# A decoder layer's last cross-attention step and its tail, put into a new order

**Trace summary.** How to read it: one execution, slowest core, us unless ns; L and a number is a source line. 1 busy time by engine, 2 the same in 40 slices (tenths; PEclk the granted TensorE clock), 3 DMA queues, 4 the chain that set the end, 5 groups by cost and what they waited for, 6 DMA issues and landing times.

```text
span 556.3 us, 14224 instructions
## 1 busy us (share of the span) xinstructions
PE 514.7 (93%) x5238; PEld 462.6 (83%) x5238; DVE 383.4 (69%) x821; ACT 364.4 (66%) x1148; POOL 249.9 (45%) x246
## 2 busy tenths in 40 slices
PE   7778999999999999999999999999999999997875
PEld 7667878887889798888899899899899899876764
DVE  5678789888963656689776576577667675663654
ACT  4165667566665697976785786796596677676431
POOL 3675685668553232221561461371372354243420
PEclk9989999999999999999999999999999999998988
DMA  8401101110110130000000000000020000000001
GB/s 280 141 2 39 39 3 39 38 38 0 41 58 2 40 132 2 2 21 1 2 21 2 1 20 2 1 19 0 0 75 0 19 1 0 19 2 1 19 1 38
DMA packets 11148, 16.13 MB, mean 29 GB/s; under 512 B 736, under 2 KB 9184, under 8 KB 11104
## 3 DMA queue, kind: packets, MB, share of 16 engines
q1 hardware_dynamic: 11104, 15.54, 8.6%
HBM read 13.44 MB, written 2.10 MB: 28 GB/s over the span
## 4 chain that ended last, share of the span: by engine, by line
PE 63%; POOL 11%; DVE 10%; issue 9%; ACT 4%; DMA 1%; SPq 0%; POOLq 0%; DVEq 0%; ACTq 0%
PE ps_p L372 9%; PE ps_p L373 7%; PE ps_p L374 7%; PE ps_o L396 6%; PE ps_s L506 5%; POOL ropec L1444 5%; PE ps_t L407 4%; ACT prob L810 3%; PE ps_x L372 3%; PE ps_x L374 3%; PE ps_x L373 3%; POOL prob L1437 3%; PE ps_p L522 3%; PE ps_p L523 2%; PE ps_p L531 2%
## 5 line engine op out<-in xcount | busy, mean ns | idle before, releaser
L810 ACT ACTIVATE prob<-prob,mx 128x128 f32<-128x128 f32 x384 | 148.8, 391 | 45.0 <-DVE mx L1108 45.0
L1437 POOL TENSOR_TENSOR prob<-prob,rc 128x512 f32<-128x512 f32 x96 | 99.3, 1040 | 121.8 <-DVE rc L1124 115.6
L810 ACT ACTIVATION_READ_ACCUMULATOR prob<-prob,mx 128x1 f32 x384 | 72.7, 189 | 0.0
L1108 DVE TENSOR_REDUCE mx<-prob 128x4 f32<-128x512 f32 x96 | 65.8, 687 | 3.2
L798 ACT ACTIVATE probT<-ps_t 128x512 f32<-128x512 f32 x96 | 51.8, 591 | 15.3 <-PE ps_t L407 14.9
L1444 POOL TENSOR_TENSOR ropec<-ropec,ropes 128x256 f32<-128x256 f32 x64 | 47.2, 760 | 6.0 <-DVE ropes L1145 6.0
L1104 DVE TENSOR_TENSOR prob<-ps_s,mask_c 128x512 f32<-128x512 f32 x64 | 43.8, 684 | 7.5 <-PE ps_s L506 7.5
L1510 POOL TENSOR_TENSOR grstd<-gvareps,neghalf 128x1 f32<-128x1 f32 x16 | 8.9, 554 | 88.6 <-DVE gvareps L1309 88.6
L1128 DVE TENSOR_TENSOR ol<-ps_o,oh 128x512 fp32r<-128x512 f32 x48 | 32.7, 682 | 18.9 <-ACT oh L798 18.9
L1124 DVE RECIPROCAL rc<-sm 128x4 f32<-128x4 f32 x96 | 16.4, 173 | 40.9 <-ACT prob L810 40.6
L372 PE MATMUL ps_p<-xh,w1h 128*128 128x256 f32 x128 | 38.0, 297 | 4.5 <-DVE ropes L1145 3.4
(11 more groups left out here) (154 smaller groups left out, 1709.5 us busy)
## 6 DMA issues: line engine op xcount, KB each, us to landing
stage<-wx SPq DMA_DIRECT2D x8, 512.0 KB, 3.4
craw<-ctxT SPq DMA_DIRECT2D x8, 256.0 KB, 2.7
out<-x_sb SPq DMA_DIRECT2D x8, 256.0 KB, 2.1
x_sb<-x SPq DMA_DIRECT2D x1, 1536.0 KB, 11.3
w1raw<-wqkv SPq DMA_DIRECT2D x2, 512.0 KB, 6.9
fraw<-wfcT SPq DMA_DIRECT2D x1, 1024.0 KB, 5.0
fraw<-wprojT SPq DMA_DIRECT2D x1, 1024.0 KB, 7.6
x_sb<-x SPq DMA_DIRECT2D x2, 256.0 KB, 4.7
```

What stands on the lines that cost most here:

```text
L810: last = nc.scalar.activation(p, p, ACT.Exp, bias=mx[:, t % 4, h:h + 1], accum_out=sm[:, t % 4, h:h + 1])
L1108: nc.vector.tensor_reduce(mx[:, t % 4, :], four(prob[:, t % 4, :]), AX_X, ALU.max, negate=True).then_inc(ph.maxed, 1)
L1437: tt(p, p, bcast(rc[:, t % 4, :], P), ALU.mult).then_inc(ph.normed, 1)
```

**Old kernel.**

- time, median of 3 runs: 558.39 us (558.27 to 558.52)
- profiled execution, its own time: 558.12 us
- span of the profile: 556.3 us
- TensorE busy: 514.7 us, 93% of the span
- VectorE busy: 383.4 us, 69%
- ScalarE busy: 364.4 us, 66%
- GpSimd busy: 249.9 us, 45%
- mean granted TensorE clock: 0.988

**Reference program.**

```python
# x, ctx: (16, 128, 256) float32
x = x + self_attention(layernorm(x))          # 8 heads of 64, rope, causal window of 64
x = x + cross_attention(layernorm(x), ctx)    # 16 heads of 64, causal
h = gelu(layernorm(x) @ ternary(W_fc).T)      # 256 -> 1024
x = x + (layernorm(h) * ln_w + ln_b) @ ternary(W_proj).T   # 1024 -> 256
```

**Patch.** The last step (i = G-1 = 7) and all behind it are written out in a new order on all four engines. In the new part z is pair 7, m pair 6 and mo pair 5. Pair 7's norm, its gelu product and everything up to the output product go row by row (`Z` has semaphores of its own for that). Score banks `ps_s`, transpose banks `ps_t`, `ps_x` and `ps_o` take gelu products, transposes and outputs, and pair 7's gelu gets two buffers of its own, laid over `q_t`, whose last reader is this step's last scores. The output is stored for pairs 0 to 6 as before, then row by row.

```diff
+        gz = [sb("gz0", [P, F], at=r_q), sb("gz1", [P, F], at=r_q + 4096)]
+        Z = FfnPhase(sem, norm_f, "z", 4)
+        late = [ps_x, ps_t[0]]
+        z_bank = [ps_t[1], ps_x]
+        def g_of(m, b):
+            return gz[b] if isinstance(m, int) and m == G - 1 else g[b]
...
 # TensorE (c_fc, c_tr take banks=, and wait on Z for pair z)
-            b_step(G - 1, None, G - 2, G - 3)
-            av_waits(X, G - 1, 3)
-            av(X, G - 1, 3, vB)
-            mo, m = G - 2, G - 1
-            c_tr(mo, 0, (C.g_ready, 4 * mo + 3), (C.g_ready, 4 * mo + 4))
-            b_out(G - 1, 1)
-            c_tr(mo, 1, (C.hl_ready, 4 * mo + 1), (C.hl_ready, 4 * mo + 2))
-            pe.wait_ge(X.resid_done, G)
-            ln_transposes(C, m)
-            c_out(mo, 0, ps_s[0])
-            c_fc(m, 0, C.hl_ready, 4 * mo + 3)
-            c_fc(m, 1, C.g_ready, 4 * m + 1)
-            c_out(mo, 1, ps_s[0])
-            c_tr(m, 0, (C.g_ready, 4 * m + 3), (C.g_ready, 4 * m + 4))
-            c_out(m, 0, ps_s[1])
-            c_tr(m, 1, (C.hl_ready, 4 * m + 1), (C.hl_ready, 4 * m + 2))
-            c_out(m, 1, ps_s[1])
+            i, z, m, mo = G - 1, G - 1, G - 2, G - 3
+            b_group(i, 0)
+            b_s(i, 2)
+            b_v(i, 1, 0)
+            b_out(i - 1, 1)
+            b_v(i, 1, 1)
+            b_group(i, 1)
+            b_s(i, 3)
+            c_tr(mo, 0, (X.v_ready, 4 * i + 3), (X.v_ready, 4 * i + 4))
+            pe.wait_ge(X.resid_done, i)
+            ln_transposes(C, m)
+            b_group(i, 2)
+            c_fc(m, 0, X.masked, T2 * G - 1, ps_s)
+            c_tr(mo, 1, (C.hl_ready, 4 * mo + 1), (C.hl_ready, 4 * mo + 2))
+            b_group(i, 3)
+            b_out(i, 0)
+            av_waits(X, i, 3)
+            av(X, i, 3, vB)
+            c_fc(m, 1, C.hl_ready, 4 * mo + 3)
+            z_ln(0)
+            pe.wait_ge(Z.resid_done, 1)
+            b_out(i, 1)
+            c_fc(z, 0, C.g_ready, 4 * m + 1, ps_s)
+            c_tr(m, 0, (C.g_ready, 4 * m + 3), (C.g_ready, 4 * m + 4))
+            z_ln(1)
+            c_out(mo, 0, ps_t[1])
+            c_fc(z, 1, C.g_ready, 4 * z + 1, ps_s)
+            c_tr(m, 1, (Z.resid_done, 2), (Z.xl_ready, 2), banks=late)
+            c_out(mo, 1, ps_t[1])
+            c_out(m, 0, ps_o)
+            c_tr(z, 0, (C.hl_ready, 4 * m + 1), (C.hl_ready, 4 * m + 2))
+            c_out(m, 1, ps_o)
+            c_tr(z, 1, (C.g_ready, 4 * z + 3), (C.g_ready, 4 * z + 4), banks=ps_s)
+            pe.wait_ge(C.resid_done, mo + 1)
+            c_out(z, 0, z_bank[0])
+            c_out(z, 1, z_bank[1])
...
 # ScalarE, the second part of its new order
+            c_hi(mo, 0)
+            x_hi(C, m)
+            exp(X, i, 6)
+            exp(X, i, 7)
+            o_hi(X, i, 1)
+            pt_copy(X, i, 2)
+            table_for(ACT.Gelu)
+            c_gelu(m, 0, ps_s)
+            o_hi(X, i, 2)
+            pt_copy(X, i, 3)
+            c_hi(mo, 1)
+            o_hi(X, i, 3)
+            c_gelu(m, 1)
+            z_hi(0)
+            c_gelu(z, 0, ps_s)
+            z_hi(1)
+            c_hi(m, 0)
+            c_gelu(z, 1, ps_s)
+            c_hi(m, 1, late)
+            c_hi(z, 0)
+            c_hi(z, 1, ps_s)
...
 # VectorE, the second half of its new order
+            mask_max(X, i, 7)
+            x_lo(C, m)
             h_lo(mo, 0)
+            recip(X, i, 6)
+            recip(X, i, 7)
+            o_lo(X, i, 1)
+            g_stats(m, 0)
+            o_lo(X, i, 2)
             h_lo(mo, 1)
+            z_resid(0)
+            z_stats(0)
+            o_lo(X, i, 3)
+            z_norm(0)
+            g_norm(m, 0)
+            z_lo(0)
+            g_stats(m, 1)
+            z_resid(1)
+            z_stats(1)
+            z_norm(1)
+            g_norm(m, 1)
+            z_lo(1)
+            g_stats(z, 0)
+            h_lo(m, 0)
+            g_norm(z, 0)
+            z_weight(0)
+            g_stats(z, 1)
+            ffn_resid(mo, ps_t[1])
+            h_lo(m, 1, late)
+            g_norm(z, 1)
+            z_weight(1)
+            h_lo(z, 0)
+            ffn_resid(m, ps_o)
+            h_lo(z, 1, ps_s)
+            z_out(0)
+            z_out(1)
```

More of the change, by code:

```diff
@@ L358, in _ @@
             out_v = out_d.rearrange("(b t) d -> t b d", t=T)
-            with sp.Fori(0, G) as i:
+            with sp.Fori(0, G - 1) as i:
                 sp.wait_ge(C.resid_done, i + 1)
                 sp.dma_start(out_v[:, bass.ds(NB * i, NB), :], x_sb[:, bass.ds(NB * i, NB), :]).then_inc(st_out, 16)
-            sp.wait_ge(st_out, 16 * G)
+            for b in range(NB):
+                row = NB * (G - 1) + b
+                sp.wait_ge(Z.resid_done, NB + b + 1)
+                sp.dma_start(out_v[:, row:row + 1, :], x_sb[:, row:row + 1, :]).then_inc(st_out, 16)
+            sp.wait_ge(st_out, 16 * (G - 1 + NB))
         @block.tensor
@@ L512, in b_out, with c_fc @@
                             lambda j: wx(1, 6 + j // 4, j % 4 * D, j % 4 * D + D), I2 // P, ps_x)
-            def c_fc(m, b, freed, count):
-                pe.wait_ge(C.xl_ready, m + 1)
+            def c_fc(m, b, freed, count, banks=ps_p):
+                if isinstance(m, int) and m == G - 1:
+                    pe.wait_ge(Z.xl_ready, b + 1)
+                else:
+                    pe.wait_ge(C.xl_ready, m + 1)
                 for s in range(2):
@@ L521, in c_fc, with c_tr_half, c_tr @@
                         w = wfc[:, d, s * 512:(s + 1) * 512]
-                        mm(ps_p[s][:, :], fh[:, d, b * T:(b + 1) * T], w, start=d == 0, stop=False)
-                        last = mm(ps_p[s][:, :], fl[:, d, b * T:(b + 1) * T], w, start=False, stop=d == DC - 1)
+                        mm(banks[s][:, :], fh[:, d, b * T:(b + 1) * T], w, start=d == 0, stop=False)
+                        last = mm(banks[s][:, :], fl[:, d, b * T:(b + 1) * T], w, start=False, stop=d == DC - 1)
                     last.then_inc(C.pj_ready, 1)
-            def c_tr_half(m, b, s, freed, count):
-                pe.wait_ge(C.gn_ready, NB * m + b + 1)
+            def c_tr_half(m, b, s, freed, count, banks=ps_p):
+                if isinstance(m, int) and m == G - 1:
+                    pe.wait_ge(Z.gn_ready, b + 1)
+                else:
+                    pe.wait_ge(C.gn_ready, NB * m + b + 1)
                 pe.wait_ge(freed, count)
                 for j in range(4):
-                    last = nc.tensor.transpose(ps_p[s][:, j * P:(j + 1) * P],
-                                               g[b][:, (4 * s + j) * P:(4 * s + j + 1) * P], ident)
+                    last = nc.tensor.transpose(banks[s][:, j * P:(j + 1) * P],
+                                               g_of(m, b)[:, (4 * s + j) * P:(4 * s + j + 1) * P], ident)
                 last.then_inc(C.gt_ready, 1)
-            def c_tr(m, b, *freed):
+            def c_tr(m, b, *freed, banks=ps_p):
                 for s in range(2):
-                    c_tr_half(m, b, s, *freed[s])
+                    c_tr_half(m, b, s, *freed[s], banks=banks)
             def c_out(m, b, bank):
@@ L787, in _, with z_ln @@
-            c_fc(m, 1, C.g_ready, 4 * m + 1)
-            c_out(mo, 1, ps_s[0])
-            c_tr(m, 0, (C.g_ready, 4 * m + 3), (C.g_ready, 4 * m + 4))
-            c_out(m, 0, ps_s[1])
-            c_tr(m, 1, (C.hl_ready, 4 * m + 1), (C.hl_ready, 4 * m + 2))
-            c_out(m, 1, ps_s[1])
+            i, z, m, mo = G - 1, G - 1, G - 2, G - 3
+            def z_ln(b):
+                pe.wait_ge(Z.xn_ready, b + 1)
+                if b:
+                    pe.wait_ge(Z.xl_ready, b)
+                for c in range(DC):
+                    last = nc.tensor.transpose(ps_t[0][:, c * GT + b * T:c * GT + (b + 1) * T],
+                                               norm_f.xn[:, b, c * P:(c + 1) * P], ident)
+                last.then_inc(Z.lnt_done, 1)
@@ L950, in abs_sum, with c_gelu, c_hi @@
                                      accum_out=asum[:, k:k + 1]).then_inc(abs_summed, 1)
-            def c_gelu(m, b):
+            def c_gelu(m, b, banks=ps_p):
                 for s in range(2):
                     act.wait_ge(C.pj_ready, m * C.U + 2 * b + s + 1)
-                    if not (isinstance(m, int) and m == 0):
+                    if not (isinstance(m, int) and m in (0, G - 1)):
                         act.wait_ge(C.gt_ready, 2 * (NB * (m - 1) + b + 1))
-                    nc.scalar.activation(g[b][:, s * 512:(s + 1) * 512], ps_p[s][:, :], ACT.Gelu
+                    nc.scalar.activation(g_of(m, b)[:, s * 512:(s + 1) * 512], banks[s][:, :], ACT.Gelu
                                          ).then_inc(C.g_ready, 1)
-            def c_hi(m, b):
+            def c_hi(m, b, banks=ps_p):
                 if not (isinstance(m, int) and m == 0):
@@ L964, in c_hi, with z_hi @@
                     act.wait_ge(C.gt_ready, 2 * (NB * m + b) + s + 1)
-                    copy(hTh[:, b, 4 * s:4 * s + 4, :], ps_p[s][:, :].rearrange("p (j n) -> p j n", j=4)
```

(135 more changed lines are left out.)

**Outcome.** The kernel now needs 3.1% less time.

The kernel after takes 541.06 us (540.9 to 541.8), against 558.45 us before. The ratio is 0.969, with a 95% interval of 0.9673 to 0.9707, so 17.4 us are gone. The profiled execution took 541.8 us, with a span of 540.0 us.

The account below looks back on a forecast made before the run. TensorE bounds the kernel but waits near the end: 14.5 us of reachable idle time plus 3 us of clock, less 2.5 us of remaining waits, gives 15.0 us gained, from 558.4 to 543.4 us, range 540 to 549.

Parts of the forecast that it names:

- What bounds the kernel there: Last 65 us: TensorE bounds but waits, idle 17.9 us; longest waits 3.6 us (gelu low halves) and 3.5 us (last norm).
- Going row by row and delayed outputs carry the gain: Tail: row 14 runs norm, product, gelu while row 15 is projected; three delayed output products fill waits; no separate size.
- Own gelu buffers: Tail: separate banks and gelu buffers let four gelu rows be in flight; no size of its own.
- Idle time within reach, 14.5 us: Last 65 us: TensorE's 17.9 us idle less the 3.4 us tail leaves 14.5 us that moved work can fill.
- 2.5 us would stay: Last 65 us: 2.5 us of waits left for VectorE's long, strictly serial order, giving a gain of 15.0 us.
- The clock, 3 of 5.1 us: Last 65 us: granted clock falls short by 5.1 us; perhaps 3 us of it return as gaps close.
- The tail of 3.4 us stays: Kernel's end: from the last addition's start at 552.89 to the span's end at 556.3, 3.4 us remain.
- The way to a slower kernel: VectorE's new order makes TensorE wait about 2 us at seven or eight handovers, clock falls: 559.5 us; slower 0.02.

**Why the prediction was right, and which terms were off.**

The prediction was 543.4 us, 540 to 549; the kernel takes 541.06 us. It gained 17.4 us where 15.0 were forecast.

The main cause: TensorE no longer waits in the last step and the tail. From 492 us to the last addition it waited 13.8 us before and waits 2.3 us after, 11.5 us less, for the same work. A further 4.8 us are the time that it needs for the same 300 matmuls; some 4 of them are its clock, which had fallen to its lower level, 1.2 GHz, behind some of the waits and now shows 1.00 up to the last addition, and the rest is the slower first product behind each wait. With 0.8 us of a shorter end that makes 17.1 us, against 17.4 by the medians.

**What bounds the kernel there.** Said: TensorE, by waits, the longest 3.6 us for the low halves of a transposed gelu and 3.5 us for pair 7's norm. Right: neither is in the trace after. With only the last step's gelu product and its preparations moved, the first of the two waits went and the kernel took 553.9 us, 4.5 less; the other three quarters came with the rest of the new order. Not foreseen: about 0.6 us of the wait for pair 7's norm was VectorE held beside GpSimd (one row's norm took 1.05 us instead of 0.40), and the new order happens to avoid it.

**Going row by row and delayed outputs carry the gain.** Right: both count. With pair 7's norm done for both rows at once the kernel took 546.9 us, 5.8 more, although filler covered all but 0.56 us of the norm's own wait. The pair's first gelu product began 5.8 us later, and the work behind it ended 6.6 us later in that trace, 3.5 us of it waits and 3.1 us slower matmuls, with the clock at 0.50 and 0.68 over 8 us. With pair 5's output products back in the step it took 545.7 us, 4.6 more: 2.7 us of waits in the places they had filled, 0.9 us more of waits where they were put, and in two of four executions about 2 us of clock. The two losses are not shares of a sum.

**Own gelu buffers.** The prediction named them together with the free banks as what lets four gelu rows be in flight. That step was wrong for the buffers: with pair 7's gelu back in pair 6's buffers the kernel took 541.6 us, and one wait of 0.55 us came back. In TensorE's order the transposes that free a buffer stand right behind the product whose gelu needs it. The banks weren't tried by themselves.

**Idle time within reach, 14.5 us.** Slightly wrong: the last of the stretches added up reached 0.7 us past the end of the span, and that was counted as idle. The waits were 13.8 us. That 2.5 us would stay met 2.3 us, but by luck: they were meant for VectorE's long order, and TensorE waits only 0.2 us for VectorE. The other 2.1 us are two waits for GpSimd's softmax in the step, 1.18 and 0.93 us, of which the first stands in the kernel before as well.

**The clock, 3 of 5.1 us.** This term was mis-sized, and it is most of the miss: TensorE's matmuls took 4.8 us less, some 4 by the clock and the rest by first products behind a wait, for which the prediction had no term. The windows of the kernel before had shown a shortfall of 5.1 us of clock, and in the kernel after none behind the mark is left. Extra matmuls that compute nothing, put into the waits of the kernel before, kept the clock at 1.00 and took it to 553.6 us, 4.8 less by the medians and 4.1 less between the same two points of the traces. The Trainium skill, in "TensorE: Matmul & The Clock Gate", section "HAM oscillation — how this bites in real kernels", says that after a long enough wait of TensorE for its data the next work starts at the lower rate. Here the trace agrees in part: behind a wait of 3.64 us the same product took 0.21 us instead of 0.12, but only from 0.95 us after the wait's end on.

**The tail of 3.4 us stays.** Off by 0.8 us: with one row in place of two the last addition takes 0.42 us instead of 0.69, and the last store carries 128 KB instead of 256 KB and lands in 1.7 us instead of 2.1. The prediction had overlooked that the change stores by rows.

**The way to a slower kernel**, VectorE's long order making TensorE wait at every handover for 2 us, did not come. VectorE was busy for 11.66 of the 13 us from 518 to 531, yet TensorE ran through them.

**What to carry to other kernels.**

At the end of a pipeline, look for products whose inputs are long ready and whose results nobody needs soon, hold them back, and put them where the last chain of norm, product and normalisation leaves TensorE idle; and start that chain on half of the last tile (here a start 5.8 us later cost 5.8 us, about half of it slower matmuls behind the waits that came with it). When idle time is added up from windows, stop at the end of the span, and count the slow stretches behind each wait as part of that wait's price. Where a wait can't be filled with work, matmuls into a bank that nobody reads can buy the clock back: here 80 of them in five waits, for 4.8 us.

**What the hardware showed that was not expected.**

VectorE's norm of one row, 128x256 out of and into SBUF with two scalars per partition, takes 0.40 us alone. Started beside GpSimd's multiplication of 128x1024 (2.34 us) it took 2.42 us, when pair 7's norm was first done for both rows at once (the kernel took 548.9 us); with the norm put ahead of the gelu norm in VectorE's order both rows took 0.73 us (546.9 us). In the kernel before, one row's norm took 1.05 us beside GpSimd's addition of the bias, which ran from 529.04 to 530.30 us. The Trainium skill, in "SBUF — State Buffer", section "SBUF: two separate sides", has the port pair that VectorE shares with GpSimd as a lock for the whole instruction and not a split of bandwidth. The 2.42 us agree with that: GpSimd's instruction had started 0.07 us earlier, and VectorE's ended 0.15 us after it.

What a wait costs in clock doesn't follow from its length alone here. Waits of 0.9 to 1.2 us in the step left the granted clock at 1.00 in every trace. Waits of 1.31 and 1.73 us one after the other brought it to 0.57 over the next 4 us window in the kernel before, and the same two waits left it at 1.00 in the run with only the step's part moved. A wait of 1.85 us brought it to 0.64 in the run with pair 5's outputs put back, where one of 1.73 us later on did not lower it, and waits of 0.86 and 2.35 us brought it to 0.50 from 532 to 536 us in the run of 546.9 us with pair 7's norm done at once. Nor is it the same in every execution of one kernel: with pair 5's outputs put back two took 544.6 and 544.8 us at a mean granted clock of 0.999 and 0.996, and two 546.6 and 546.9 us at 0.991.
